# Second attention stage of a three-stage kernel: query and key weights folded into one projection, the roots of two LayerNorms taken in one call, and three wide operations moved from ScalarE and VectorE to GpSimd

### What is the reference?

```
h = tok_ref(x, ...)            # embedding, attention, feed-forward, two global LayerNorms
h = h + attn_ref(layernorm(h), ...)      # the stage that the change acts on
h = h + ffn_ref(layernorm(h), ...)       # gated merge of 8 task vectors into the weights

def layernorm(x, eps=1e-5): return (x - mean(x)) / sqrt(var(x) + eps)      # per token

def attn_ref(minibatch, Wk, bk, Wq, bq, Wv, bv):
    keys, queries, values = minibatch @ Wk + bk, minibatch @ Wq + bq, minibatch @ Wv + bv
    logits = einsum('btk,bsk->bts', queries, keys)
    logits = where(triu(ones((t, t)), k=1), -inf, logits)
    probs = softmax(logits, axis=1) / sqrt(128)      # over the queries, not over the keys
    return minibatch + einsum('bts,bsv->btv', probs, values)
```

### What was edited?

- The logits (n·Wq + bq)·(n·Wk + bk)^T are taken as n times one projection of n, made with the folded weights and bias. The part of them that depends on the key alone comes out as a 129th column of the value projection and enters the bias of the exponential (full_max, exp_bias). TensorE and ScalarE make the folded weights once, ahead of the second stage. The two mask products become one.
- The aggregates, roots and shifts of both LayerNorms of a step, the first of block t and the second of block t - 6, are made together on tiles of four columns instead of two.
- norm_h goes from ScalarE, scale_v and norm_m go from VectorE to GpSimd. The copy keep_m falls away.

In the diff, "..." stands for lines left out: unchanged ones, the layout of inputs and tiles, names of semaphores, and bodies of functions that stand in the listing above.

```diff
--- before.py
+++ after.py
...
@@ -356,6 +355,14 @@
...
         BEFORE_BIASES = 4
+        M_LAG = 6
+
+        def run(i, stage, lag):
+            if 0 <= i - lag < NB:
+                stage(i - lag, (i - lag) % 2)
+
+        def both(t):
+            return slice(0 if t < NB else 2, 4 if t >= M_LAG else 2)
...
@@ -372,6 +379,11 @@
...
             eng.nop(nofuse=True)
+
+        k_s = qk_s[:, :, 1, :]
+
+        def nT_of(b):
+            return (nT[:, b % 2, :], qk_s[:, b % 2, 0, :])[b // 2 % 2]
...
@@ -516,6 +528,13 @@
...
             partition_mean(0, 0)
+            pe.wait_ge(ld_attn, 16 * 2)
+            pe.wait_ge(qk_copied, NB)
+            pe.matmul(bank[0][:, 0:D], awkT, awqT, start=True, stop=True)
+            pe.matmul(bank[0][:, D:D + 1], awkT, abq, start=True, stop=True)
+            pe.matmul(bank[0][:, D + 1:D + 2], awqT, abk, start=True, stop=True)
+            pe.matmul(bank[0][:, D + 2:D + 3], abq.to_broadcast([P, P]), abk, start=True, stop=True)\
+                .then_inc(fold_pe, 1)
...
@@ -563,7 +582,7 @@
...
             partition_mean(1, 1)
-            pe.wait_ge(ld_attn, 16 * 2)
+            pe.wait_ge(fold_act, 4)
...
@@ -587,31 +606,28 @@
...
                 for k in range(2):
-                    mm = pe.transpose(t_b[:, T + k * P:T + (k + 1) * P], x13_s[:, u, k * P:(k + 1) * P], ident)
+                    mm = pe.transpose(t_b[:, T + k * P:T + (k + 1) * P], x13[:, b, k * P:(k + 1) * P], ident)
                 mm.then_inc(m_turned, 1)
...
             def project(b, u):
                 after(pe, nT_ready, b + 1)
-                after(pe, qk2_copied, b)
+                after(pe, k_copied, b)
+                pe.matmul(qk_b[:, 0:T], awqT, nT_of(b), start=True, stop=True).then_inc(k_projected, 1)
                 after(pe, v_copied, b)
                 for k in range(2):
-                    pe.matmul(qk_b[:, k * T:(k + 1) * T], aw[:, k, :], nT[:, u, :], start=True, stop=True)
-                for k in range(2):
-                    mm = pe.matmul(v_b[:, k * P:(k + 1) * P], nT[:, u, k * P:(k + 1) * P], aw[:, 2, :],
+                    mm = pe.matmul(v_b[:, k * (D + 1):(k + 1) * (D + 1)], nT_of(b)[:, k * P:(k + 1) * P], awvx,
                                    start=True, stop=True)
-                mm.then_inc(qkv_ready, 1)
+                mm.then_inc(v_projected, 1)
             def logits(b, u):
-                after(pe, qk2_copied, b + 1)
                 after(pe, cprobs_ready, b)
-                pe.matmul(l_b[:, 0:T], qk_s[:, u, 1, 0:P], qk_s[:, u, 0, :], start=True, stop=False,
+                pe.matmul(l_b[:, 0:T], ident_b[:], maskT[:].rearrange("p k t -> p (k t)"), start=True, stop=False,
                           skip_group_check=True)
-                pe.matmul(l_b[:, T:T + P], qk_s[:, u, 1, P:T], qk_s[:, u, 0, P:T],
-                          start=False, stop=False, skip_group_check=True)
-                pe.matmul(l_b[:, 0:P], ident_b[:], maskT[:], start=False, stop=False,
+                after(pe, k_copied, b + 1)
+                pe.matmul(l_b[:, P:P + T], k_s[:, u, 0:P], nT_of(b), start=False, stop=False,
                           skip_group_check=True)
-                pe.matmul(l_b[:, T:T + P], ident_b[:], maskT[:], start=False, stop=True,
-                          skip_group_check=True).then_inc(logits_ready, 1)
+                pe.matmul(l_b[:, 0:P], k_s[:, u, P:T], nT_of(b)[:, P:T],
+                          start=False, stop=True, skip_group_check=True).then_inc(logits_ready, 1)
...
@@ -759,6 +775,12 @@
...
             round_x(1, 1)
+            act.wait_ge(fold_pe, 1)
+            act.activation(awqT, bank[0][:, 0:D], ACT.Copy).then_inc(fold_act, 1)
+            act.activation(columns(attn_in, "attn", "abq", "abk"), bank[0][:, D:D + 2], ACT.Copy).then_inc(fold_act, 1)
+            for k in range(2):
+                act.activation(abv[:, k * (D + 1) + D:(k + 1) * (D + 1)], bank[0][:, D + 2:D + 3], ACT.Copy)\
+                    .then_inc(fold_act, 1)
...
@@ -784,13 +806,8 @@
...
-            def norm_h(b, u):
...
             def norm_n(b, u):
-                after(act, shift1_ready, b + 1)
+                after(act, shift_ready, b + 1)
                 after(act, n_turned, b - 1)
...
@@ -800,24 +817,21 @@
             def copy_nT(b, u):
...
                 after(act, m_turned, b + 1 - (L_TM - L_TN))
-                after(act, qkv_ready, b - 1)
-                act.activation(nT[:, u, :], t_b[:, 0:T], ACT.Copy).then_inc(nT_ready, 1)
-
-            def bias_qk(b, u):
-                after(act, qkv_ready, b + 1)
+                after(act, logits_ready, b - 3)
+                act.activation(nT_of(b), t_b[:, 0:T], ACT.Copy).then_inc(nT_ready, 1)
+
+            def bias_k(b, u):
+                after(act, k_projected, b + 1)
                 after(act, logits_ready, b - 1)
-                for k in range(2):
-                    ins = act.activation(qk_s[:, u, k, :], qk_b[:, k * T:(k + 1) * T], ACT.Identity,
-                                         bias=acol[:, k:k + 1])
-                ins.then_inc(qk2_copied, 1)
+                act.activation(k_s[:, u, :], qk_b[:, 0:T], ACT.Identity, bias=abk).then_inc(k_copied, 1)
             def exponentials_c(b, u):
...
                 pr = prob[:, u].rearrange("p k t -> p (k t)")
-                act.activation(pr[:, 0:T], l_b[:, 0:T], ACT.Exp, bias=nmax[:, u, 0:1],
+                act.activation(pr[:, 0:T], l_b[:, P:P + T], ACT.Exp, bias=nmax[:, u, 0:1],
                                accum_out=psums[:, u, 0:1])
-                act.activation(pr[:, T:T + P], l_b[:, T:T + P], ACT.Exp, bias=nmax[:, u, 1:2],
+                act.activation(pr[:, T:T + P], l_b[:, 0:P], ACT.Exp, bias=nmax[:, u, 1:2],
                                accum_out=psums[:, u, 1:2]).then_inc(cprobs_ready, 1)
...
@@ -829,7 +843,8 @@
...
-            pipeline(act, [(norm_h, 0), (norm_n, 2), (copy_nT, 3), (copy_mT, 9), (exponentials_c, 5), (bias_qk, 4), (relu_gate, 10)], NB)
+            act.wait_ge(fold_act, 4)
+            pipeline(act, [(norm_n, 2), (copy_nT, 3), (copy_mT, 9), (exponentials_c, 5), (bias_k, 4), (relu_gate, 10)], NB)
...
@@ -1027,50 +1042,57 @@
...
-            def aggregate_h(b, u):
...
-            def shift_h(b, u):
...
+            def aggregate(t):
+                u, parts = t % 2, [(bn1, k) for k in range(2) if t < NB] + [(bn2, k + 2) for k in range(2) if t >= M_LAG]
+                after(dve, shift_ready, t - 1)
+                if t < NB:
+                    dve.wait_ge(bn1_ready, t + 1)
+                if t >= M_LAG:
+                    dve.wait_ge(bn2_ready, t - M_LAG + 1)
+                dve.nop(nofuse=True)
+                for bn, k in parts:
+                    ins = dve.bn_aggr(mv[:, u, k, :], bn[:, u, k % 2, :])
+                ins.then_inc(aggr_ready, 1)
+
+            def shift(t):
+                u, w = t % 2, both(t)
+                after(dve, rstd_ready, t + 1)
+                after(dve, n_ready, min(t - 1, NB))
+                after(dve, m_ready, t - 1 - M_LAG)
+                dve.scalar_tensor_tensor(nm[:, u, w], mv[:, u, w, 0], -1.0, rs[:, u, w],
+                                         mult, mult).then_inc(shift_ready, 1)
...
             def bias_v(b, u):
-                after(dve, qkv_ready, b + 1)
+                after(dve, v_projected, b + 1)
                 after(dve, vp_ready, b - 1)
-                dve.tensor_tensor(v_s[:, u, :], v_b[:, 0:T], abv, add).then_inc(v_copied, 1)
+                dve.tensor_tensor(v_s[:, u].rearrange("p k d -> p (k d)"), v_b[:, 0:2 * (D + 1)], abv, add)\
+                    .then_inc(v_copied, 1)
             def column_max(b, u):
...
                 after(dve, ncmax_ready, b - 1)
-                dve.tensor_reduce(rmax[:, u, 0:1], l_b[:, 0:T], AX.X, ALU.max)
-                dve.tensor_reduce(rmax[:, u, 1:2], l_b[:, T:T + P], AX.X, ALU.max).then_inc(cmax_ready, 1)
-
-            def negate_max(b, u):
+                dve.tensor_reduce(rmax[:, u, 0:1], l_b[:, P:P + T], AX.X, ALU.max)
+                dve.tensor_reduce(rmax[:, u, 1:2], l_b[:, 0:P], AX.X, ALU.max).then_inc(cmax_ready, 1)
+
+            def full_max(b, u):
                 after(dve, cmax_ready, b + 1)
+                after(dve, v_copied, b + 1)
+                dve.tensor_tensor(fullmax[:, u, :], rmax[:, u, :], v_s[:, u, :, D], add).then_inc(fullmax_ready, 1)
+
+            def exp_bias(b, u):
+                after(dve, fullmax_ready, b + 1)
                 after(dve, cprobs_ready, b - 1)
-                dve.tensor_scalar(nmax[:, u, :], rmax[:, u, :], -1.0, None, mult).then_inc(ncmax_ready, 1)
+                dve.tensor_tensor(nmax[:, u, :], v_s[:, u, :, D], fullmax[:, u, :], sub).then_inc(ncmax_ready, 1)
...
-            def scale_v(b, u):
...
             def residual_c(b, u):
...
@@ -1079,18 +1101,6 @@
             def stats_h2(b, u):
...
                 row_stats([res2[:, b, 0:P], res2[:, b, P:T]], bn2, u, bn2_ready)
-
-            def aggregate_h2(b, u):
...
```

(139 more changed lines are left out.)

### What does the profiler show before the change?

The page is one execution under the profiler, slowest core; times in us unless marked ns, Lnnn a source line. Parts: engine busy times, 40 slices in busy tenths (PEclk is TensorE's granted clock), DMA queues, the critical chain, the costliest instruction groups (busy, mean ns, idle before and its releaser), DMA issues. The chain is left out here.

```text
span 302.5 us, 6182 instructions
## 1 busy us (share of the span) xinstructions
PE 268.0 (89%) x1814; PEld 242.0 (80%) x1814; DVE 245.3 (81%) x755; ACT 150.7 (50%) x419; POOL 167.4 (55%) x240
## 2 busy tenths in 40 slices
PE   5999999969999995278899999998999899999981
PEld 4899999957787873166789998887999899888881
DVE  1898888966578686458899998887779679999995
ACT  2165455652656446367689997643001544444410
POOL 0532236022857746653655553338879577777752
PEclk9999999997999999559999999999979999999997
DMA  7993000000000000000000000000000001111111
GB/s 209 388 437 155 2 1 0 3 0 2 0 0 1 2 2 0 0 0 2 1 0 4 0 4 0 3 1 2 0 2 0 2 0 35 38 35 37 36 55 52
DMA packets 6559, 11.44 MB, mean 38 GB/s; under 512 B 504, under 2 KB 5240, under 8 KB 6144
## 3 DMA queue, kind: packets, MB, share of 16 engines
q1 hardware_dynamic: 6528, 11.06, 10.1%
HBM read 8.96 MB, written 2.10 MB: 37 GB/s over the span
## 5 line engine op out<-in xcount | busy, mean ns | idle before, releaser
L1199 POOL TENSOR_SCALAR onehot<-z_all,res 128x256 fp32r<-128x256 int32 x16 | 14.8, 926 | 33.0 <-PE bank L465 25.8
L717 PE MATMUL bank<-w2m,z_all 128*128 128x128 f32 x256 | 31.2, 275 | 0.6 <-DVE z_all L1154 0.6
L717 PEld LDWEIGHTS bank<-w2m,z_all 128*128 128x128 f32 x256 | 29.9, 192 | 0.8 <-issue 0.8
L1238 POOL TENSOR_TENSOR hid_lo<-hid_act,hid_hi 128x512 fp32r<-128x512 f32 x16 | 20.7, 1296 | 17.4 <-ACT hid_hi L772 16.8
L848 ACT ACTIVATE z_all<-bank,b1m 128x256 f32<-128x256 f32 x32 | 13.4, 470 | 31.9 <-PE bank L707 31.9
L705 PE MATMUL bank<-w_hi,x_hi 128*128 128x256 f32 x64 | 19.5, 305 | 3.8 <-POOL x_lo L1300 3.0
L1300 POOL TENSOR_TENSOR x_lo<-w1m,x_hi 128x512 fp32r<-128x512 f32 x16 | 20.9, 1307 | 0.0
L984 DVE TENSOR_SCALAR hid_hi<-bank,nbvec 128x512 fp32r<-128x512 f32 x16 | 12.0, 747 | 10.2 <-PE bank L545 9.4
L746 ACT ACTIVATE probT<-bank 128x512 f32<-128x512 f32 x16 | 9.6, 597 | 19.5 <-PE bank L483 19.5
L738 ACT ACTIVATE prob<-bank,nmax 128x256 f32<-128x256 f32 x32 | 14.8, 471 | 7.4 <-DVE nmax L908 7.3
L642 PE MATMUL bank<-gdiag,tv 128*128 128x128 f32 x128 | 17.4, 294 | 1.2 <-DVE gdiag L1103 1.2
(11 more groups left out here) (229 smaller groups left out, 954.9 us busy)
## 6 DMA issues: line engine op xcount, KB each, us to landing
tv<-in_tv_W SPq DMA_DIRECT2D x2, 2048.0 KB, 18.0
out<-prob SPq DMA_DIRECT2D x16, 128.0 KB, 1.8
z_all<-in_x SPq DMA_DIRECT2D x1, 1024.0 KB, 9.2
later_in<-in_later SPq DMA_DIRECT2D x1, 647.0 KB
z_all<-in_x SPq DMA_DIRECT2D x2, 256.0 KB, 5.6
z_all<-in_x SPq DMA_DIRECT2D x1, 512.0 KB, 7.1
res<-in_ffn SPq DMA_DIRECT2D x1, 512.0 KB, 10.1
res<-in_tables SPq DMA_DIRECT2D x1, 261.5 KB, 2.9
```

The lines of the kernel that those rows point to most:

```text
L717: mm = pe.matmul(o_b[u][:, k * P:(k + 1) * P], hid2[:, u, f, k * P:(k + 1) * P], w2m[:, b, f, :], start=(f == 0), stop=(f == FCH - 1))
L1238: pool.tensor_tensor(hid_lo[:, f, :], hid_act[:, k, :], hid_hi[:, f, :].bitcast(F32), ALU.subtract).then_inc(lo_pool, 1)
```

### What were the times without the change?

| | |
|---|---|
| time, median of 3 | 306.24 us (305.46 to 306.29) |
| the profiled execution | 304.25 us, span 302.5 us |
| stage of the second attention | about 122 to 207 us of the span |
| busy in 160 to 170 us (of 10 us) | PE 10.00, DVE 9.84, ACT 9.71, POOL 5.37 |
| one query/key projection call (L598), 256 columns, two instructions | 0.39 us each |
| scaling of the values (L1070), two of 128 columns | 0.28 us each |
| normalization of h (L789), 128x256, ScalarE | 0.61 us |

### What did the forecast say?

The prediction took a VectorE-GpSimd circle as the new limit; full steps +4 us, splits +1.5 us, shorter last steps -1.5 us and folding about 0 led to 310 us, between 299 and 319 us.

### Did it help?

Slower: a run takes 3.6% more time than it did.

The changed kernel takes 316.61 us (median of 4, 316.28 to 317.33) against 305.85 us for the kernel before (median of 4, 304.54 to 306.29). The ratio is 1.0362 (95% interval 1.0324 to 1.0401): slower by 10.8 us. The profiled execution took 316.58 us, with a span of 314.8 us against 302.5 us. In two of the runs further down some executions took 4 to 5% longer than the others of the same kernel; these are named there and left out of medians and ratios.

The account below looks back on a forecast made before the run.

Parts of the forecast that it names:

- VectorE and GpSimd would close a circle near 4.0 us a step: Mid-stage: roots about 1.5 us with addition and handovers, plus VectorE's 2.45 us from shift to last aggregate, limit each step.
- some ten full steps would cost 4 us, at 4.3 us each: Middle of the stage: some ten full steps of about 4.3 us instead of 3.9 us, +4 us.
- the splits would cost 1.5 us more in a fuller GpSimd: GpSimd's queue in the stage: splits for the later weight merge meet a fuller GpSimd, +1.5 us.
- the last steps would become 1.5 us shorter: End of the stage: shorter last steps, -1.5 us.
- nothing would change behind the stage: After the stage, where the kernel is unchanged: the forecast's sum has no term for it.
- the folding itself would cost about nothing: Making the folded query and key weights ahead of the second stage: about 0 us in the sum.
- a small VectorE operation would be held by a running GpSimd one, and more often than before: VectorE on SBUF in the stage: more holds like the shift's 1.21 us instead of 0.15 us beside a split.
- TensorE, VectorE and ScalarE were all full before: Middle of the stage, kernel before: all three almost without idle time in a step of 3.88 us.

### Why was the prediction right in direction and wrong in size?

The main cause of the 10.8 us: the change put GpSimd in series with the other engines. One call of the roots of both LayerNorms ties the last aggregate of a step to the first shift of the next, and three wide operations stand in the same in-order row, so what GpSimd does there is waited for. The fold of the query and key weights alone took 304.74 us, no more than the kernel before; with the one call of the roots added it took 312.81 us, with the three wide operations added 318.16 us, and with both, which is the changed kernel, 316.61 us. With six splits of 1.26 us, which prepare the later weight merge, taken out of GpSimd's row of the stage, the changed kernel took 307.83 us.

The forecast added up to +4 us. The profiled executions differ by 12.3 us: 6.4 us from the first block to block 15 of the second attention, 1.5 us in its last steps, 4.7 us behind it, where the kernel is unchanged, and -0.3 us ahead of it. The steps of the prediction, one by one:

- **That VectorE and GpSimd would close a circle near 4.0 us a step** was right. The power on four columns took 1.04 us (estimated 1.0 us), the three wide operations 0.55, 0.88 and 0.8 us (estimated 2.0 to 2.9 us in all). Full steps without a split took 3.9 to 4.5 us, 4.1 us on average, against 3.9 us before, except for one of 5.83 us in which TensorE went at half clock. The circle through the roots is shown by itself: with the wide operations back on ScalarE and VectorE the step was 4.41 us and the time 312.81 us, and leaving out one addition ahead of the power, which relieves VectorE of nothing, brought the time to 305.34 us.
- **That some ten full steps would cost 4 us, at 4.3 us each,** was too much: at 4.1 us they cost some 2 us. With the splits moved away in both kernels, the stretch up to block 15 took 61.7 us in the changed kernel and 59.7 us in the kernel before.
- **That the splits would cost 1.5 us more in a fuller GpSimd** was too little: they cost some 4.4 us more. In the kernel before, GpSimd waited for VectorE between its roots; the splits there held the shift once and the negation of the maxima twice, for 1.07 to 1.21 instead of 0.15 us each, and cost 2.7 us of the stretch up to block 15. In the changed kernel each of the four splits in the loop begins together with the shift, as both follow the same root, and holds it for 1.22 to 1.23 instead of 0.16 us. That alone makes a step 1.0 us longer: with the wide operations back on ScalarE and VectorE, where nothing on GpSimd waits behind a split, a step with one took 5.43 instead of 4.41 us. In the changed kernel the four also stand between the roots and norm_h, norm_m, scale_v, which the read on TensorE waits for, and two more stand ahead of the first norm_h, which before ran on ScalarE beside them. How these ways share the cost was not separated. Moving the six away shortened this stretch from 68.8 to 61.7 us, by 7.1 us, of which 1.7 us were a spell of half clock: TensorE had been idle for most of 2 us behind a split when its clock fell. The rows of the kernel before to read were the split of 1.26 us that began right behind a root and the shift of 1.21 us beside it: the place of both in the circle had to be followed, not only the length. That the forecast for this stretch, +4 and +1.5 us, comes near the measured 6.4 us is luck: the one was 2 us too much, the other 2.9 us too little.
- **That the last steps would become 1.5 us shorter** was wrong: they became 1.5 us longer, 29.8 instead of 28.3 us. With the wide operations back on ScalarE and VectorE they took 27.1 us, so it is these. In the last steps VectorE and TensorE also do the first merges of the weights, in order, and a late value from GpSimd holds both: TensorE was idle for 2.44 us ahead of one read until GpSimd's scale_v had ended, and VectorE for 2.97 us until the merge that follows that read had ended.
- **That nothing would change behind the stage**, which the sum put at nothing without a reason, is the step that failed most: the time there rose from 91.0 to 95.7 us, because TensorE ran at 1.2 instead of 2.4 GHz for longer (6.8 instead of 1.7 us lost). Without the lost time both are near 89 us. It is no accident of one execution: the mean granted clock was 0.928 to 0.937 in all four executions of the changed kernel, and 0.940 to 0.961 in those of the kernel before. The second spell of half clock began at about 227 us with TensorE busy without a gap since 220 us; ahead of that, from 216 to 220 us, it had been busy for 2.3 of 4 us. The loss does not follow GpSimd's share in the work: it was 5.1 us with the fold alone and 3.4 us with the one call of the roots added. Why one kernel has a longer spell than another was not settled.
- **That the folding itself would cost about nothing** was right in the total, 304.74 us, as two changes cancelled: its stage was 3.5 us shorter than before, and behind it 3.4 us more were lost to the clock.
- **That a small VectorE operation would be held by a running GpSimd one, and more often than before,** was right for the splits, which held the shift four times instead of once, and wrong for the operations that were moved: beside norm_h the shift took 0.15 to 0.17 us.
- **That TensorE, VectorE and ScalarE were all full before** is shown for VectorE: with the fold alone, which relieves TensorE and ScalarE but not VectorE, the full step stayed at 3.88 us. Whether one of the other two would have held it there too was not tested.

What is left open: how the last steps' and the clock's part depend on each other. With the roots apart and the wide operations on GpSimd the step was 4.43 us, as GpSimd's own sum says, and the stretch up to block 15 took 6.7 us more than with the fold alone; but the time was 318.16 us, another 6.7 us above that, which lies in the last steps (4.9 us, with 1.7 us of half clock among them) and behind the stage (1.7 us).

The Trainium skill (GPSIMD Engine Reference, section 3.1) puts the best GpSimd loop at about 1.8 cycles an element at 1.2 GHz, so an estimate by it is 1.5 ns for one more column. The trace agrees only in part: from the 378 ns of scale_v on 128 columns to the 555 ns of norm_h on 256 it is 1.4 ns a column, but from the 449 ns of norm_m, which like norm_h is a product and a sum, it is 0.8 ns. The measured times decide.

### What carries over to other kernels?

When work moves to an engine with idle time, follow its queue: list in order what it will run between the value that it waits for and the value that others wait for, and count everything in between, unrelated work too, as time of the circle: a full step with a split in it took 5.0 us, one without 4.1 us. Joining two small calls into one saves their overhead, but makes each result wait for the later of the two inputs; see which engine's way from one result to the next input then lies between two calls. A gain inside one stage should also be checked against the stage behind it, where TensorE's clock can take it back.

### What did the runs show of the hardware that was not expected?

- In the kernel before with its splits moved, a VectorE cast of 128x256 ended 15.25 us after its start instead of 0.28 us, while GpSimd ran two-input operations one behind the other until 236.0 us. The Trainium skill (SBUF — State Buffer, section "Who interferes with whom") says that a cast can need the port pair shared with GpSimd, and that whoever issues first holds it for the whole instruction; here the cast lasted over some twenty GpSimd instructions, not one. It happened in one profile; in the changed kernel with its splits moved the same cast took 0.30 us beside the same GpSimd operations.
- Beside a split, a GpSimd operation with two input tiles, VectorE's shift of four columns took 1.23 us and ended with it; beside norm_h, a GpSimd operation with one input tile and two scalars, it took 0.16 us.
- GpSimd's operation on 128 columns with two scalars took 0.45 us as a product and a sum (norm_m in the changed kernel), and 0.79 us as a difference and a product (norm_m in a run of the wide operations with the roots apart).
- TensorE's granted clock fell to half, at 227 us of the changed kernel, in a stretch in which it was busy throughout, and stayed there for about 10 us.
